# PSUM banks given out piece by piece from a table, in place of a ring of two-bank units, in a four-layer transformer kernel

**Profiler page.** How to read it: one execution, slowest core, us unless ns; L and a number is a source line. 1 busy time by engine, 2 the same in 40 slices (tenths; PEclk the granted TensorE clock), 3 DMA queues, 4 the chain that set the end, 5 groups by cost and what they waited for, 6 DMA issues and landing times.

```text
span 1402.2 us, 39334 instructions
## 1 busy us (share of the span) xinstructions
PE 1086.9 (78%) x16860; PEld 804.9 (57%) x16860; DVE 817.8 (58%) x2355; ACT 569.3 (41%) x991; POOL 458.8 (33%) x540
## 2 busy tenths in 40 slices
PE   5799946889885494576888888888888887762996
PEld 3577745778774273353555555656565554442885
DVE  6477763567886012335748677685848574733332
ACT  3133202355452130232374563737374553450442
POOL 3133241333564153213132213232322403022576
PEclk9899977999986697697999999999999998776998
DMA  9960005534240411221121120212221200103695
GB/s 375 409 252 18 14 29 183 171 101 127 70 151 24 108 58 43 56 58 48 50 58 49 51 65 21 69 54 57 59 57 48 59 11 15 51 18 107 152 218 114
DMA packets 86607, 128.86 MB, mean 92 GB/s; under 512 B 14625, under 2 KB 67234, under 8 KB 86018
## 3 DMA queue, kind: packets, MB, share of 16 engines
q1 hardware_dynamic: 70274, 110.16, 25.0%
q0 software_dynamic: 11936, 14.10, 4.2%
q10 hardware_dynamic: 4224, 2.10, 0.5%
HBM read 53.16 MB, written 47.19 MB: 72 GB/s over the span
## 4 chain that ended last, share of the span: by engine, by line
PE 36%; DVE 25%; issue 11%; ACT 10%; POOL 8%; DMA 6%; SPq 2%; POOLq 1%; DVEq 0%; ACTq 0%
DVE mx L1561 10%; ACT MW L1824 5%; POOL xs L1961 2%; PE ps L1024 2%; PE ps L1010 2%; DVE bst L1058 2%; PE ps L808 2%; PE ps L982 2%; DVE mx L1552 2%; PE ps L822 2%; POOL rst L1907 2%; PE ps L734 2%; PE ps L721 1%; PE ps L925 1%; PE ps L838 1%
## 5 line engine op out<-in xcount | busy, mean ns | idle before, releaser
L1561 DVE TENSOR_REDUCE mx<-ps 128x2 f32<-128x1024 f32 (+3 forms) x176 | 188.5, 1119 | 33.6 <-PE ps L955 33.5
L1824 ACT ACTIVATE MW<-ps 128x1024 f32<-128x1024 f32 x160 | 154.8, 1029 | 73.9 <-PE ps L967 73.7
L1961 POOL DMA_INDIRECT xs<-xr,sidu x96 | 95.9, 999 | 139.2 <-DVE sidu L1217 103.5
L1904 POOL TENSOR_SCALAR rst<-bmv 128x4 f32<-128x4 f32 x64 | 15.9, 249 | 294.0 <-DVE bmv L1061 293.3
L982 PE MATMUL ps<-MW,Vp 128*16 128x128 f32 x2560 | 87.8, 279 | 3.4 <-ACT MW L1824 3.3
L1985 POOL DMA_INDIRECT out_dram<-qf,toku x46 | 71.5, 1555 | 38.7 <-DVE toku L1616 29.5
L955 PE MATMUL ps<-K,Q 64*128 64x512 bf16 (+3 forms) x512 | 62.6, 318 | 21.7 <-DVE mx L1561 14.4
L559 PE MATMUL ps<-W,xr 128*128 128x128 f32 x192 | 36.3, 321 | 52.0 <-DVE xr L1071 39.6
L1816 ACT ACTIVATE MW<-ps 128x1024 f32<-128x1024 f32 x64 | 63.4, 1026 | 26.7 <-PE ps L887 24.7
L982 PEld LDWEIGHTS ps<-MW,Vp 128*16 128x16 f32 x2560 | 64.1, 98 | 14.7 <-ACT MW L1824 4.2
L1648 ACT COPY XT<-ps 128x512 f32<-128x512 f32 x48 | 28.2, 587 | 105.5 <-PE ps L559 89.9
(11 more groups left out here) (346 smaller groups left out, 2651.8 us busy)
## 6 DMA issues: line engine op xcount, KB each, us to landing
xs<-hb SPq DMA_DIRECT2D x52, 528.0 KB, 14.6
MW<-l_moe_dram SPq DMA_DIRECT2D x19, 768.0 KB, 5.2
MW<-l_moe_dram SPq DMA_DIRECT2D x23, 578.0 KB, 5.2
Q<-spl SPq DMA_DIRECT2D x48, 128.0 KB
K<-spl SPq DMA_DIRECT2D x48, 128.0 KB
Q<-spm SPq DMA_DIRECT2D x48, 128.0 KB
K<-spm SPq DMA_DIRECT2D x48, 128.0 KB
MW<-l_moe_dram SPq DMA_DIRECT2D x16, 256.0 KB, 4.9
```

Source lines behind the costliest of these rows:

```text
L1561: V.tensor_reduce(out=mx[1][:, :, s0:s0 + ns, t], in_=p.rearrange("p (e n) -> p e n", e=2)[:, :, 0:ns * nk].rearrange("p e (s k) -> p e s ...
L1824: A.activation(P3[k % 2][:, 1024 * half:1024 * half + 1024], p, ACT.Exp).then_inc(drained[u], 1)
L1961: G.indirect_dma_start(out=xs[L], out_offset=bass.IndirectOffsetOnAxis(ap=sidu[:, 4 * b + t:4 * b + t + 1], axis=0), in_=src[:, t, :], in_ ...
```

**Old kernel.**

| what | value |
|---|---|
| time, median of 3 runs | 1408.21 us (1402.86 to 1408.97) |
| the profiled execution | 1404.03 us, span 1402.2 us |
| TensorE matmul busy | 1086.9 us (78%), 16860 instructions |
| TensorE weight load busy | 804.9 us (57%) |
| VectorE busy | 817.8 us (58%), 2355 instructions |
| ScalarE busy | 569.3 us (41%), 991 instructions |
| GpSimd busy | 458.8 us (33%), 540 instructions |
| mean granted TensorE clock | 0.901 |
| chain that ended last | PE 36%; DVE 25%; issue 11%; ACT 10%; POOL 8%; DMA 6% |

**Task.**

```python
x = x + L0_attn(ln(x))   # causal linear scores, 16 heads of 8, no softmax
x = x + L0_ffn(ln(x))    # 4 groups of 2 experts, tokens routed to one group
x = x + L1_attn(ln(x))   # elu(q)+1, elu(k)+1, kv = sum k v^T, out = q kv / (q sum k)
x = x + L1_ffn(ln(x))    # router softmax, 8 experts with a capacity, relu
x = x + L2_attn(ln(x))   # window of +-32 keys, softmax
x = x + L2_ffn(ln(x))    # silu(x Wg) * (x Wu), then Wd, 384 wide
x = x + L3_attn(ln(x))   # rope, pages of 32 causal, softmax
x = x + L3_ffn(ln(x))    # 8 experts of 512, the best one for each token, gelu
```

**Change tried.** Every step that writes PSUM is now called wide (two neighbouring banks) or narrow (one bank). A table of digits names the first bank of each, in TensorE's order. Each bank has its own pair of semaphores, filled and drained, and before a step TensorE waits for the last users of the banks that it takes, one wait or two. In the first stage the table repeats 0246. In the stage of layers 2 and 3 bank 6 is in the table too, and the attention output of layer 2 (l2_o) is an ordinary narrow result; the one of layer 3 keeps bank 7. The counts of the router (t_c) move from column 512 to column 64, so that both lie in one bank. In the last expert stage each half of g3_up takes one bank. The lists of steps, the instructions that compute, and the m1_up and g0_up steps' sizes are as before. In every TensorE step with a unit, `e.wait_ge(drained[u], n)` has become `vacant(e, key)`.

```diff
-UNITS = {"l0a_n": 1, "l0_q": 1, "l0_kv": 1, "l0_st": 1, "l0_sc0": 2, "l0_sc1": 2, "l0_o": 1, "l0_pj": 1,
-         "g0_up": 2, "g3_up": 2, "m1_up": 2,
-         "l1a_n": 1, "l1_q": 1, "l1_kv": 1, "l1_st": 1, "l1_o": 1, "l1_tr": 1, "l1_pj": 1,
-         "l2a_n": 1, "l2_q": 1, "l2_v": 1, "l2_n2": 1, "l2f_n": 1, "l2f_0": 1, "l2f_1": 1, "l2f_2": 1, "l2f_o": 1,
-         "l3a_n": 1, "l3_q": 1, "l3_lat": 1, "l3_k": 1, "l3_v": 1, "l3_n2": 1}
+HALVES = ({"l0_sc0", "l0_sc1", "g0_up", "g3_up", "m1_up"} | {f"l2_m{_t}" for _t in range(4)} | {f"l2_e{_t}" for _t in range(4)}
+          | {f"l3_e{_k}" for _k in range(len(BLK3))})
+WIDE = HALVES - {"g3_up"} | {"l0_q", "l0_kv", "l0_st", "l0_o", "l1_kv", "l1_o", "l2_q", "l2_v", "l2f_0", "l2f_1", "l2f_2", "l3_q", "l3_k"}
+WIDE |= {f"l3_m{_k}" for _k in range(len(MAX3))}
+NARROW = {"g3_up", "l0a_n", "l0_pj", "l1a_n", "l1_q", "l1_st", "l1_tr", "l1_pj", "l2a_n", "l2_n2", "l2f_n", "l2f_o", "l3a_n", "l3_lat", "l3_v", "l3_n2"}
 for _t in ("l0", "l1", "l3"):
-    UNITS |= {_t + "f_n": 1, _t + "t_r": 1, _t + "t_c": 1}
+    NARROW |= {_t + "f_n", _t + "t_r", _t + "t_c"}
 for _t in ("l2", "l3"):
-    UNITS |= {f"{_t}_t{_i}": 1 for _i in range(4)} | {_t + "_u": 1, _t + "_j": 1}
-UNITS |= {f"l2_m{_t}": 2 for _t in range(4)} | {f"l2_e{_t}": 2 for _t in range(4)}
-UNITS |= {f"l3_m{_k}": 1 for _k in range(len(MAX3))} | {f"l3_e{_k}": 2 for _k in range(len(BLK3))}
+    NARROW |= {f"{_t}_t{_i}" for _i in range(4)} | {_t + "_u", _t + "_j"}
+NARROW |= {f"l2_o{_t}" for _t in range(4)}
 
 FILL = (ORDER0["PE"] + ORDER1["PE"] + [("m1_up", e) for e in range(NEXP)]
         + ORDER2["PE"] + [("g3_up", s) for s in range(SLOTS[3])])
+BANKS = """
+02460246024602460246024602460246024602460246024602460246024602460246024602460246024602460246024602460246020424020424021314025035124503053143
+02503042431432432114324103202302332502403402314054410530315515502403555231015231402402402402402402541524250303424030404625032602621540204650
+20646321566135025135024062406240240245024052032252420415304263513503523203505230402415256304303502502503502406240624064026102461630530253240
+26520520462035025245325124026025025125325425035020420424025026402640240246134022510416405512461520513612502520560452152402402502402343502502
+40240250240246024602512406250264164052421424164143135135024024605225015045035204302505024625024035024025032406240250254125304502401460413651
+41240350240240350552302660240351242340620651350240250240264026414603501340530624023035420635305352024025026032520530035035135032044035025135
+02402406240624064026540531540530220230641361035352516022425502054046255321351531520246141304642066530530252040241255204240250305042030240240
+2402402402402402402402402402402402402402
+"""
...
-def count_units():
-
-    out, at, uses = {}, {3: 0, 4: 0}, [0] * 4
+def place():
+
+    out, user, uses = {}, {}, [0] * 8
+    digits = iter("".join(BANKS.split()))
     for name, b in FILL:
-        ring = 4 if name[:2] == "l0" else 3
-        for k in range(UNITS.get(name, 0)):
-            u = at[ring] % ring
-            out[name, b, k] = (u, uses[u])
-            at[ring] += 1
-            uses[u] += 1
+        if name not in WIDE and name not in NARROW:
+            continue
+        for k in range(2 if name in HALVES else 1):
+            home = int(next(digits))
+            banks = range(home, home + (2 if name in WIDE else 1))
+            ahead = sorted({user[x] for x in banks if x in user})
+            out[name, b, k] = (home, uses[home], ahead)
+            uses[home] += 1
+            for x in banks:
+                user[x] = (home, uses[home])
     return out
 
 
-UNIT = count_units()
+UNIT = place()
...
         def unit(key, k=0):
-            u, n = UNIT[key[0], key[1], k]
-            return u, n, ps[:, 2 * u:2 * u + 2, :].rearrange("p a n -> p (a n)")
+            u, n, _ = UNIT[key[0], key[1], k]
+            return u, n, ps[:, u:u + (2 if key[0] in WIDE else 1), :].rearrange("p a n -> p (a n)")
+
+        def vacant(e, key, k=0):
+            for bank, uses in UNIT[key[0], key[1], k][2]:
+                e.wait_ge(drained[bank], uses)
 
         def after(key, k=0):
-            u, n = UNIT[key[0], key[1], k]
-            return n + 1
+            return UNIT[key[0], key[1], k][1] + 1
...
-                e.wait_ge(drained[u], n)
+                vacant(e, (f"l{L}t_c", b))
                 PE.matmul(p[:, 0:4 * E], w("causal"), hot, start=True, stop=True)
-                PE.matmul(p[:, 512:512 + 4 * E], w("ones"), hot, start=True, stop=True).then_inc(filled[u], 1)
+                PE.matmul(p[:, 64:64 + 4 * E], w("ones"), hot, start=True, stop=True).then_inc(filled[u], 1)
...
             def out_t(key, l, t):
                 u, n, p = unit(key)
                 rows = opb[l][t % 2]
-                e.wait_ge(og_out[l], 4 * key[1] + t + 1)
-                e.wait_ge(drained[u], n)
+                if l == 0:
+                    e.wait_ge(drained_of((f"l2_o{t}", key[1])), after((f"l2_o{t}", key[1])))
+                else:
+                    e.wait_ge(sem["og_out"], 4 * key[1] + t + 1)
...
-                    e.wait_ge(og_out[0], 4 * b + t)
+                    u, n, p = unit((name, b))
+                    vacant(e, (name, b))
                     for c in range(2):
                         for h in range(H):
                             g, j = h // 4, h % 4
                             at = 128 * g + 64 * c
                             o = col(h)[0] + 256 * c + 64 * col(h)[1]
-                            m = PE.matmul(ps[32 * j:32 * j + 16, 6, at:at + 64], Vp[0][:, 2 * t + c, h, :], P2[t % 2][:, o:o + 64],
+                            m = PE.matmul(p[32 * j:32 * j + 16, at:at + 64], Vp[0][:, 2 * t + c, h, :], P2[t % 2][:, o:o + 64],
                                           start=True, stop=True, tile_position=(0, 32 * j), skip_group_check=True)
-                    m.then_inc(pvd[0], 1)
+                    m.then_inc(filled[u], 1)
                 elif name[:4] in ("l2_t", "l3_t"):
...
-                    if t > 1 or b:
-                        e.wait_ge(pvd[0], 4 * b + t - 1)
+                    old = (f"l2_o{t - 2}", b) if t > 1 else (f"l2_o{t + 2}", b - 1)
+                    if old[1] >= 0:
+                        e.wait_ge(filled_of(old), after(old))
...
-                    e.wait_ge(pvd[0], 4 * b + t + 1)
-                    A.copy(opb[0][t % 2].rearrange("p g q -> p (g q)"), ps[:, 6, :]).then_inc(og_out[0], 1)
+                    u, n, p = unit((name, b))
+                    e.wait_ge(filled[u], n + 1)
+                    A.copy(opb[0][t % 2].rearrange("p g q -> p (g q)"), p).then_inc(drained[u], 1)
```

More of the change, by code:

```diff
@@ L319 @@
          "bias_done", "stk0", "stk1", "max_row0", "max_row1",
-         "pv0", "pv1", "og_out0", "og_out1",
+         "pv", "og_out",
          "logits_on", "hot", "tsub", "texp", "slots", "scatter0", "scatter1", "y0_in", "y1_in", "mixed",
@@ L326 @@
         + [f"{n}{k}" for n in ("hi", "rest", "mid", "low", "max_hi", "max_mid", "max_low") for k in range(2)]
-        + [f"x_in{b}" for b in range(8)] + [f"filled{u}" for u in range(4)] + [f"drained{u}" for u in range(4)])
+        + [f"x_in{b}" for b in range(8)] + [f"filled{u}" for u in range(8)] + [f"drained{u}" for u in range(8)])
 def build(nc, inp, out):
@@ L336, in build @@
         sem = {n: ctx.enter_context(nc.semaphore(n)) for n in SEMS}
-        filled = [sem[f"filled{u}"] for u in range(4)]
-        drained = [sem[f"drained{u}"] for u in range(4)]
-        stk, pvd, og_out, max_row = [[sem[f"{n}{i}"] for i in range(2)] for n in ("stk", "pv", "og_out", "max_row")]
+        filled = [sem[f"filled{u}"] for u in range(8)]
+        drained = [sem[f"drained{u}"] for u in range(8)]
+        stk, max_row = [[sem[f"{n}{i}"] for i in range(2)] for n in ("stk", "max_row")]
         stats, rstd_on, xn_done = [[sem[f"{n}{k}"] for k in range(4)] for n in ("stats", "rstd", "xn_done")]
@@ L556, in turn_ln @@
                 e.wait_ge(xn_done[k], no + 1)
-                e.wait_ge(drained[u], n)
+                vacant(e, key)
                 for t in range(4):
@@ L657, in pe_program @@
                         u, n, p = unit((name, b), half)
-                        e.wait_ge(drained[u], n)
+                        vacant(e, (name, b), half)
                     for pp in range(2):
@@ L717, in g0_up @@
                     u, n, p = unit(("g0_up", s), k)
-                    e.wait_ge(drained[u], n)
+                    vacant(e, ("g0_up", s), k)
                     for jj in range(2):
@@ L818, in pe_program @@
                     u, n, p = unit(("m1_up", x), k)
-                    e.wait_ge(drained[u], n)
+                    vacant(e, ("m1_up", x), k)
                     for jj in range(2):
@@ L978, in pe_program @@
                     if kt == 0:
-                        e.wait_ge(og_out[1], 4 * b + t)
+                        e.wait_ge(sem["og_out"], 4 * b + t)
                     for h in range(H):
@@ L984, in pe_program @@
```

(18 more changed lines are left out.)

9 lines of the change are left out of this document (4 added, 5 removed).

**Predicted.** TensorE was taken as the busiest engine, 86% busy and partly waiting for two-bank units; 1408 - 20 (recovered waits) - 2 (linear-attention layer) + 4 (additional waits) = 1390 us, 1369 to 1409 in 8 of 10 cases.

**Effect.** Slower: a run takes 0.97% more time than it did.

The kernel became slower: 1418.94 us (median of 10 runs, 1415.4 to 1426.22) against 1406.61 us (median of 10, 1401.84 to 1409.96) beside it, a ratio of 1.0097 with a 95% interval of 1.0075 to 1.0119. The forecast was 1390 us.

What follows compares the result with a forecast made beforehand.

Steps and rivals of the forecast that it cites:

- What bounds the kernel there: Interleaved attention layers: TensorE is busiest, 86% busy, idle 21.8 us in two batches, partly waiting for units still being read.
- The size of the waits: Last two layers: TensorE's four largest rows of waits for two-bank units sum to 31.3 us, about 50 us with smaller ones.
- The row of 4.1 us: Last two layers: smallest of the four waits taken as largest, 14.4 + 7.2 + 5.6 + 4.1 = 31.3 us.
- The step that failed: Last two layers: giving one-bank results one bank and freeing bank 6 recovers 40% of 50 us of waits, 20 us.
- The possible gain: Last two layers: 20 us recovered from TensorE's waits for two-bank units, estimated at 50 us.
- The linear-attention layer: Linear-attention layer: its waits are mostly for data, so the change gives perhaps 2 us.
- Additional waits: Waits on two banks instead of one unit, and work only moving its wait to VectorE, take back about 4 us.
- The strongest way to the other side: Layer 2's attention output, without own bank and in a mistimed table: 32 blocks wait 0.6 us more, 19 us; 1427 us.

**Why the prediction was wrong.**

The main cause of the slowdown is the table itself: in the stage of layers 2 and 3 its digits name banks that are still being read while others are free. TensorE takes its steps strictly in order, so that each such wait holds up everything behind it. Waits for banks in that stage rose from 78.6 to 104.8 us, and those during which another fitting place was free from 46 to 77 us. That the digits are to blame is shown by exchanging them alone: with the places of before in the new code the kernel took 1409.23 us (ratio 1.0023), with the table of the change in the linear-attention stage only 1408.59 us (1.0014), with all of it 1418.94 us (1.0097), and with a table computed from the drain times of the trace before, called the refitted table here, 1390.68 us (0.9892). Comparisons over five batches run from one batch's layer-2 down projection to the one five batches on.

- **What bounds the kernel there.** The prediction said that TensorE is the busiest engine, 86% busy, and partly waits for units that VectorE or ScalarE still read. Right: all tables leave its busy time in five batches at 332 to 342 us and move mostly its idle time, 56.9 us before, 65.8 in the change, 50.4 with the refitted table.
- **The size of the waits.** It estimated about 50 us, from four rows of waits (31.3 us) and a guess at the smaller ones. Counted from the drains there were 78.6 us before, over half of TensorE's 146.9 idle us in the stage. The row of 4.1 us that it took as the fourth largest is not: two rows of the same view, transposes of attention outputs (L592) waiting for a place that ScalarE or VectorE still reads, have 4.3 and 4.2 us. They hardly change the sum, but they are the narrow results that the change does help.

```profile
PE ps L592 <- ACT MW L1824: 4.3, 6, 0.9
PE ps L592 <- DVE mx L1561: 4.2, 13, 0.4
```

- **The step that failed.** "I take 40% of the 50 us as recovered: 20 us." This took it for granted that finer pieces shorten waits, whatever the table says. The narrow results, of one bank, did wait less (all of them together 32 to 18 us, the transposes of layer 3 7.4 to 1.1 us). But the wide score blocks, of two banks, over which VectorE takes maxima and ScalarE exponentials, waited more: 20.8 to 30.4 us for the first kind in layer 3, 5.6 to 20.6 us for the second. A ring has a property that the table gave up: a place comes round again only after three results. The change's table gave 113 of 520 wide results of the stage a bank that one of the two results before had, and these waited for 51.8 us of the 104.8. This could have been counted from the table in the diff, without a trace. A short distance alone does no harm where the banks are drained by then: the refitted table has 33 such results, which wait 2.9 us in all.
- **The possible gain.** A table that fits took 15 us off, near the 20 that the prediction hoped for. That nearness is partly luck: bank waits fell by 51.3 us and 30% of that came back as time, where the prediction had 50 us of waits in all and 40% of them. The idea was sound and its execution was not, and the prediction judged only the idea.
- **The linear-attention layer.** It was to give 2 us. With the table there alone the kernel ran at 1.0014 (0.9997 to 1.0032), where the new code with the old places ran at 1.0023 (1.0006 to 1.0039): no gain or loss that stands out of the noise.
- **Additional waits.** 4 us were put down for waits on two banks and for work that moves its wait. The code alone, with the old places, cost 0.23%, 3 us, though there no result waits for two different places. Where in the change one does and its banks are free, TensorE's idle time before it is no longer than with the old places (median difference 0 ns, over 137 results). So the double wait shows no cost, and what the 3 us are is open.
- **The strongest way to the other side** was named as a table that fits another timing, together with the own bank that the attention output of layer 2 lost, at 1427 us. The first half of that is what happened, as far as the table does not fit the drain times. The second is not: these outputs wait 2.9 us in all, 1.9 before, and a refitted table that gives them their own bank back was not faster (1410.76 us) but 20 us slower; everything else then shares one bank less. At 1427 us the way was priced 8 us too high.

Not every bank wait costs time. With 53 digits changed so that no result follows into the bank of the one just before it, waits for banks fell by 13.6 us (those of layer 3's blocks for ScalarE's exponentials from 14.8 to 5.9), and the kernel still took 1417.89 us. ScalarE works on each half of such a block for 1.02 us while TensorE fills it in 0.40 us, so that a wait that is taken away there can come back later; that it does is argued and not shown. VectorE's idle time before its maxima fits better, though not in every case: 37.8 us in the change and 40.8 us in that variant, 33.6 us before and 29.2 us with the refitted table, but also 33.7 us with the banks always given out longest ago (1399.67 us), which was faster than before (ratio 0.9946).

The Trainium skill, in "Perfetto Trace Analysis", section "Matmuls", says that independent matmul groups should rotate through PSUM banks, so that reading one out overlaps with the matmuls of the next. The traces agree, and show how much rotation matters: the order of the places alone moved the time from 1390.68 to 1418.94 us.

What stays open: which of the digits cost. Bank waits of the stage rose by 26.2 us and the stage by 8.0 us, spread over some 200 waits of mostly under 1.1 us, so most of the added waiting cost nothing in the end, and the one kind that was taken out alone did not bring it back. Why the table was drawn up as it was can't be seen from the runs either. The refitted table follows the drain times of one trace; how it would do under another timing was not tried.

**What to carry to other kernels.**

Static placement is a schedule: before a table takes the place of a ring, count for each result how many results ago its buffer was given out, and set the table beside the drain times of a real trace; a wait during which another fitting buffer was free is one that the table made. Giving out what was given out longest ago needs no timing and already made this kernel 0.5% faster; measured drain times made it 1.1% faster. And test a striking wait before blaming it: taking away the most striking kind here changed the time by no more than the noise.

**What the runs showed of the hardware.**

With the refitted table that keeps bank 6 for layer 2's attention output, the five batches ran at a mean granted clock of 0.97 (1 is the 2.4 GHz level), against 0.99 with the places of before in the new code (the ring) and 1.00 in the change. TensorE's busy time for the same work was 341.5 us against 335.6 and 334.3, and that accounts for the whole 5.7 us by which its five batches are longer than the ring's. The table of banks given out longest ago also had 0.97 there, with 337.6 us busy. Each figure is from one profiled execution, so that a cause in the tables is not shown.

ScalarE's exponentials of layer 3, the same 160 instructions on 128 x 1024 floats, took 1025 to 1033 ns on average before, in the change and with four other tables, but 1067 ns with the refitted table and 1070 ns with the banks given out longest ago, the two fastest. What makes them longer there is open.
